# Decoder layer on one core: the three copies of a batch's spread queries made by GpSimd once and by DMA twice

## The edit

GpSimd spreads the queries into slot 0 only and signals once per batch. After the bias load of step 4 the sync engine waits for that signal and issues two DMAs, from slot 0 to slots 1 and 2, for the next batch (96 partitions x 3584 B each). TensorE's first scores of a batch wait for the spread and for these two DMAs.

```diff
--- before.py
+++ after.py
@@ -592,6 +592,7 @@
         q_got = [k.sem("b_q_even"), k.sem("b_q_odd")]
         stack_got = [k.sem("b_stack_even"), k.sem("b_stack_odd")]
         m_got = [k.sem("b_m_even"), k.sem("b_m_odd")]
+        qk_got = [k.sem("b_qk_even"), k.sem("b_qk_odd")]
         o_put = [k.sem("b_o_even"), k.sem("b_o_odd")]
         bias_got = [[k.sem(f"b_bias_{b}_{j}") for j in range(QC)] for b in ("even", "odd")]
         hat_put = k.sem("b_hat_put")
@@ -665,7 +666,7 @@
 
             def next_queries(i, n):
 
-                positive(sp, qk_made, QC * (seq(i, n) - 1))
+                positive(sp, qk_made, seq(i, n) - 1)
                 positive(sp, qm_made, seq(i, n) - 1)
                 src = xq_split.rearrange("s (g r) (b t) -> s r b g t", g=NG, t=T)
                 for row, part in ((0, 0), (1, 1), (2, 0)):
@@ -682,6 +683,14 @@
                 for row, part in ((0, khi), (1, khi), (2, klo)):
                     sp.dma_start(stack[32 * row:32 * row + 32, n % 2, g, :].bitcast(F32),
                                  part[32 * g:32 * g + 32, n % 2, :].bitcast(F32)).then_inc(stack_got[n % 2], 16)
+
+            def more_queries(i, n):
+
+                sp.wait_ge(qk_made, seq(i, n) + 1)
+                for j in range(1, QC):
+                    sp.dma_start(qstack[0:96, n % 2, j, :, :].rearrange("p g c -> p (g c)").bitcast(F32),
+                                 qstack[0:96, n % 2, 0, :, :].rearrange("p g c -> p (g c)").bitcast(F32))\
+                      .then_inc(qk_got[n % 2], 16)
 
             def negated_maxima(i, n):
 
@@ -709,6 +718,8 @@
                     if live(i, p) and (c + QC < NC or live(i, p + 2)):
                         sp.wait_ge(s_made, NC * seq(i, p) + c + 1)
                         bias(p, (c + QC) % NC)
+                    if c == 4 and live(i, p + 1):
+                        more_queries(i, p + 1)
                     if c in (3, 5, 6, 8) and live(i, p + 1):
                         stack_keys(i, p + 1, (3, 5, 6, 8).index(c))
 
@@ -740,7 +751,8 @@
             def scores(i, n, c):
                 if c == 0:
                     pe.wait_ge(stack_got[n % 2], 16 * 3 * NG * (pair(i, n) + 1))
-                    pe.wait_ge(qk_made, QC * (seq(i, n) + 1))
+                    pe.wait_ge(qk_made, seq(i, n) + 1)
+                    pe.wait_ge(qk_got[n % 2], 16 * (QC - 1) * (pair(i, n) + 1))
                     pe.wait_ge(m_got[n % 2], 16 * QC * (pair(i, n) + 1))
                 pe.wait_ge(bias_got[n % 2][c % QC], 16 * (CQ * pair(i, n) + c // QC + 1))
                 positive(pe, e_made, NC * seq(i, n) + c - 1)
@@ -958,11 +970,10 @@
 
                     positive(pool, s_made, NC * (seq(i, n) - 1))
                     pool.wait_ge(q_got[n % 2], 64 * (pair(i, n) + 1))
-                    for j in range(QC):
-                        pool.tensor_tensor(qstack[0:96, n % 2, j, :, :].rearrange("p g (h q) -> p g h q", h=GH),
-                                           strided(qs[:, n % 2, :, :], [[T, NG], [0, GH], [1, T]]),
-                                           strided(mask4[0:96], [[0, NG], [1, GH], [0, T]]), ALU.mult)\
-                            .then_inc(qk_made, 1)
+                    pool.tensor_tensor(qstack[0:96, n % 2, 0, :, :].rearrange("p g (h q) -> p g h q", h=GH),
+                                       strided(qs[:, n % 2, :, :], [[T, NG], [0, GH], [1, T]]),
+                                       strided(mask4[0:96], [[0, NG], [1, GH], [0, T]]), ALU.mult)\
+                        .then_inc(qk_made, 1)
                 if live(i, p + 2):
                     spread_max(i, p + 2)
                 if later(i, p + 3):
```

## The computation

```python
q_in = _layernorm(decoder_hidden, gamma, beta)
kv_in = _layernorm(encoder_output, gamma, beta)
q = q_in @ Wqkv[:D_MODEL].T
k = kv_in @ Wqkv[D_MODEL:2 * D_MODEL].T
v = kv_in @ Wqkv[2 * D_MODEL:].T
...
q = _rope(q, cos[:L_q], sin[:L_q])
k = _rope(k, cos[:L_kv], sin[:L_kv])
scores = jnp.einsum('bhqd,bhkd->bhqk', q, k) * SCALE
scores = scores + _temporal_bias(L_q, L_kv)[None, None, :, :]
attn = jax.nn.softmax(scores, axis=-1)
attended = jnp.einsum('bhqk,bhkd->bhqd', attn, v)
```

## The kernel as it stood

| what | before |
|---|---|
| median of 3 runs | 1282.99 us (1279.7 to 1283.52) |
| profiled execution: time, span | 1282.31 us, 1280.4 us |
| PE, DVE, ACT, POOL busy, share of the span | 79%, 76%, 54%, 62% |
| mean granted TensorE clock | 0.898 of full speed |
| moved by DMA | 168.94 MB |
| copies of split keys into `stack` | 384 of 187.5 KB |
| loads of bias nodes | 384 of 91.0 KB |

### Its profile

How to read it: one execution, slowest core, us unless ns; L and a number is a source line. 1 busy time by engine, 2 the same in 40 slices (tenths; PEclk the granted TensorE clock), 3 DMA queues, 4 the chain that set the end, 5 groups by cost and what they waited for, 6 DMA issues and landing times. The chain is left out here.

```text
span 1280.4 us, 33097 instructions
## 1 busy us (share of the span) xinstructions
PE 1005.7 (79%) x10840; PEld 712.9 (56%) x10840; DVE 973.9 (76%) x2479; ACT 696.6 (54%) x1138; POOL 790.3 (62%) x942
## 2 busy tenths in 40 slices
PE   3467327999999999999999999999999997830570
PEld 3215214666666666666666666666666665830450
DVE  4887848899898989988998889989898981470014
ACT  2334123666667766676766667766667755220332
POOL 2253038687788887788787778887788870107241
PEclk8789667999999999999999989999999999855695
DMA  6100044666666667665667766666766553901103
GB/s 195 48 1 1 35 112 107 146 164 170 172 166 147 154 160 168 174 169 146 154 164 172 174 150 152 154 156 167 178 169 149 131 142 97 336 0 33 40 28 95
DMA packets 97354, 168.94 MB, mean 132 GB/s; under 512 B 49994, under 2 KB 69242, under 8 KB 96792
## 3 DMA queue, kind: packets, MB, share of 16 engines
q1 hardware_dynamic: 95640, 165.98, 51.7%
q0 software_dynamic: 1664, 2.31, 0.6%
HBM read 80.89 MB, written 13.95 MB: 74 GB/s over the span
## 5 line engine op out<-in xcount | busy, mean ns | idle before, releaser
L894 DVE TENSOR_REDUCE b_mx<-psum 128x1 f32<-128x500 f32 x672 | 434.4, 668 | 52.4 <-PE psum L801 51.3
L848 ACT ACTIVATE b_prob<-psum 125x896 f32<-125x896 f32 x384 | 352.3, 917 | 90.6 <-PE psum L749 81.2
L801 PE MATMUL psum<-b_khi,b_qmax 128*128 128x500 f32 x672 | 312.3, 471 | 11.0 <-DVE b_mx L894 6.9
L749 PE MATMUL psum<-b_qstack,b_stack 123*125 123x224 f32 x1536 | 247.2, 284 | 47.7 <-DMA b_qstack<-bias_nodes 28.6
L749 PEld LDWEIGHTS psum<-b_qstack,b_stack 123*125 123x125 f32 x1536 | 217.7, 191 | 79.6 <-DMA b_qstack<-bias_nodes 35.9
L734 PE MATMUL psum<-b_prob,cross_vx 125*32 125x112 f32 x6144 | 229.1, 267 | 0.7 <-ACT b_prob L848 0.5
L734 PEld LDWEIGHTS psum<-b_prob,cross_vx 125*32 125x32 f32 x6144 | 135.6, 110 | 131.6 <-issue 125.5
L801 PEld LDWEIGHTS psum<-b_khi,b_qmax 128*128 128x128 f32 x672 | 129.4, 193 | 74.9 <-issue 40.8
L859 ACT ACTIVATE xin<-xin,ctx_shift,ctx_rstd 125x128 f32<-125x128 f32 x372 | 161.6, 486 | 6.0 <-POOL ctx_shift L186 6.0
L962 POOL TENSOR_TENSOR b_qstack<-b_qs,ct 96x896 fp32r<-96x896 f32 x96 | 158.5, 1677 | 0.0
L985 POOL TENSOR_TENSOR b_klo<-b_k,b_khi 128x500 fp32r<-128x500 f32 x96 | 129.3, 1347 | 14.1 <-POOL b_k L982 0.5
(11 more groups left out here) (207 smaller groups left out, 1148.5 us busy)
## 6 DMA issues: line engine op xcount, KB each, us to landing
b_stack<-b_khi SPq DMA_DIRECT2D x256, 187.5 KB, 3.3
b_qstack<-bias_nodes SPq DMA_DIRECT2D x384, 91.0 KB
b_stack<-b_klo SPq DMA_DIRECT2D x128, 187.5 KB, 3.6
xin<-ctx_in SPq DMA_DIRECT2D x32, 672.0 KB
c_w<-w SPq DMA_DIRECT2D x2, 2048.0 KB, 11.8
o_sums<-b_o SPq DMA_DIRECT2D x32, 112.0 KB, 2.4
c_o<-o_sums SPq DMA_DIRECT2D x4, 896.0 KB, 7.6
b_qs<-xq_split SPq DMA_DIRECT2D x96, 28.0 KB, 1.7
```

The lines of the kernel that those rows point to most:

```text
L749: mm = pe.matmul(psum[0:CH, 2 * (c % 2) + g // 2, GC * (g % 2):GC * (g % 2 + 1)], stack[0:97 + 2 * HAT, n % 2, g, c * CH:(c + 1) * CH], qs ...
L801: pe.matmul(psum[:, BK[j % 2], 0:KB], qmax[:, n % 2, :, :].rearrange("p h q -> p (h q)")[:, m * 128:(m + 1) * 128], khi[:, n % 2, r * KB:( ...
L848: act.activation(prob[:, c % 3, :].rearrange("p (a c) -> p a c", a=2), psum[0:CH, 2 * (c % 2):2 * (c % 2) + 2, 0:HALF], ACT.Exp).then_inc( ...
L894: dve.tensor_reduce(mx[:, j % NMX, j // NMX:j // NMX + 1], psum[:, BK[j % 2], 0:KB], AX.X, ALU.max).then_inc(g_red, 1)
```

## Expected

TensorE and the sync queue's copies were taken to bind together: 2.9 us of copies less 0.6 us recovered leaves 2.3 us per batch, 71 us over some 31 batches, so 1283 + 71 = 1354 us, range 1310 to 1385 us.

## On the chip

Change in run time: +6.5%.

With the change the kernel takes 1365.87 us in the median (1356.58 to 1374.83) against 1283.26 us before, a ratio of 1.0648 (95% interval 1.0602 to 1.0694): 82.6 us slower. The profiled execution's span went from 1280.4 to 1354.7 us. The four executions of the changed kernel lie in two pairs, near 1357 us at a mean granted clock of 0.874 and near 1375 us at 0.862, and the profile is of the first pair, so what follows accounts for 74.3 us of the loss.

The account below looks back on a forecast made before the run.

Parts of the forecast that it names:

- GpSimd's saved time is worth nothing: GpSimd, two spreads per batch: taking 3.35 us from it only lengthens its wait for VectorE; worth 0.
- The opposite case: Bias nodes land in time and VectorE's reductions come about 0.6 us per batch sooner: 1265 us; chance of faster 0.07.
- The copies hold up bias nodes in a full stretch: Sync queue after chunk 4's scores: copies delay bias nodes of chunks 8 and later; TensorE already waits 1.0 us per batch.
- The size of the delay: Two copies, 0.69 MB per batch, at 238 GB/s on full DMA engines: 2.9 us, with no slack to cover it.
- The 0.6 us per batch to be made good: Scalar and vector work catches up while TensorE stands: 0.6 us per batch taken off, an estimate.
- The clock: A fall of the granted clock in TensorE's longer waits would add to the loss; no size given.

## Looking back

### Why the prediction was right, and where its sum was not

The main cause of the loss of 82.6 us is that two copies, 0.69 MB per batch, were put on the DMA engines ahead of the bias nodes of chunk 10, for which TensorE already waited, and into the part of each period that leaves these engines little room: between the first score products of chunks 4 and 10 they were busy to 0.89 before and to 1.01 after. (A period has 12 steps, one for each chunk of context rows.) With the same copies moved to step 10 of the period, where the DMA engines had been busy to 0.27 and 0.20 before (630.4 to 635.0 us), the kernel took 1297.5 us instead of 1365.87; with them left in step 4 at a quarter of their bytes, 1307.3 us.

- **GpSimd's saved time is worth nothing: right.** It had waited 4.0 us per batch for VectorE and then waited 9.8 us. With its part of the change alone the kernel took 0.9985 of the time before (0.9961 to 1.0009). The opposite case, that VectorE's reductions get faster beside a lighter GpSimd, did not come: one took 668 ns before, after, and with GpSimd's part alone.
- **The copies hold up bias nodes in a full stretch, and TensorE has no slack for it: right, but for one chunk only.** The prediction spoke of chunks 8 and later. The wait sits at chunk 10 alone; steps 2 to 8 have the same length before and after.
- **The size of the delay: missed.** The prediction took the copies' full time at 238 GB/s, 2.9 us, because it held the stretch for full. The step that ends with the wait grew by 1.40 us (2.99 to 4.39), half of that: the bias nodes were issued 0.81 us later and took 0.60 us longer from there. The prediction had read the DMA share from 618.9 us on, and the copies belong some 4 us ahead of that: the sync engine issues them 1.2 us behind the first score product of chunk 4, which was at 613.5 us in the profile before. From chunk 4 to chunk 10 the DMA engines were busy to 0.89 of 15.7 us before, so 1.8 us were free, and to 1.01 of 17.1 us with the change. As an estimate, 2.9 us of copies less 1.8 us of room leave 1.1 us of delay, against the 1.40 us measured; what makes up the other 0.3 us is not shown.
- **The 0.6 us per batch to be made good: missed, in its sign.** The steps after the wait did not shrink; steps 10, 11, 0 and 1 grew by 1.26 us together.
- **The clock: named, but left out of the sum.** The time at 1.2 GHz rose from 6.8 to 95.6 us between 240 and 1075 us of the span, most of it right behind TensorE's wait. With matmuls put into that wait the low time was 3.4 us, step 10 fell by 0.66 us per batch and the kernel took 1349.0 us, 17 us less than the changed kernel's median. So about half of the 1.26 us is the clock; the rest was not taken apart.

These are the two stretches of the profile before that the prediction's reading of a full stretch left out (length; busy PE, PEld, DVE, ACT, POOL; clock, DMA share, GB/s):

```profile
614.30:616.60 2.30, 2.30 (x37) 1.75 (x40) 2.30 (x8) 1.54 (x3) 2.30 (x2) 1.00 0.87 188
616.60:618.90 2.30, 2.30 (x35) 1.77 (x31) 2.30 (x8) 1.56 (x3) 2.30 (x2) 1.00 0.71 188
```

Thus 1354 us lies near 1366 because two misses offset each other: a delay put at twice its size, and a later cost that was not counted. The measured sum is 1.40 us of waiting and 1.26 us behind it, 2.66 us per batch in batches 4 to 27 and 74.7 us over 31 periods. The profiled execution lost 74.3 us; the median of four lost 82.6 us, because two of them took 18 us longer, at a mean granted clock of 0.862 instead of 0.874.

The rival that is hardest to tell from this in the trace, the sync engine's time for two more issues, can carry 23 us at most: that is all that two issues with a quarter of the bytes cost, and they took the engine as long (1.53 us per pair beside 1.57). Issuing the whole copies from ScalarE's queue, which leaves the sync engine with its old list, made it worse, 1416.2 us: a wait of 3.7 us per batch instead of 2.3. The Trainium skill, DMA: Bandwidth & Descriptors, Rules for kernel authors, says that spreading DMAs over several issuing engines does not bring bandwidth, since all run on the same 16 engines, and only saves issue time. This case agrees that it brings no bandwidth: the step that ends with the wait grew by 2.80 us (2.99 to 5.79) on the second queue, and by 1.40 us on the first. No issue time was saved here where it counted: the sync engine issued the bias nodes of chunk 10 1.27 us later than before with the copies on the second queue, and 0.81 us later with them on its own, as its issues right behind ScalarE's copies took longer. Why they did, and why the second queue is the worse one, was not tried out.

### What to carry to other kernels

Before moving work to DMA, read the DMA share by stretch, not over the span: the mean of 0.53 before the change hid 9 us per period at 0.93 to 1.02, and the same bytes cost 82.6 us ahead of that stretch and 14 us behind it, at 0.2 to 0.3. Read the share from the point where the new transfers are issued: here that was 4 us earlier, where there was still room. Look for the load with the least slack that will be issued behind the new transfers, and count not only its wait but also what TensorE's clock does after it. A wait put into an in-order issuing engine delays everything behind it. In a kernel that copied only a quarter of each row, but in which GpSimd made all three spreads and the sync engine waited for the third before it issued the copies, the step that ends with TensorE's wait took 5.81 us in the batches in which the sync engine stood, and 2.89 us in the others. It took 1356.6 us in all; with one spread and no such wait, quarter copies took 1307.3 us.

### What the runs showed of the hardware that was not expected

- With the change TensorE stands for 2.35 us ahead of chunk 10 in the mean, and the granted clock fell to 0.5 behind that wait in 17 of the 24 batches 4 to 27. Before, at 0.95 us, it did so in one of them; with the copies on ScalarE's queue, at 3.75 us, in all 24.
- Putting matmuls with no use into a wait made the kernel faster, by 17 us of 1366 in the median.
- The same two copies cost more from a second queue than from the full one: 132 us against 82.6 us.
